# Four fused layers on eight cores: z passes reordered, the graph bias and the token choice as fp32r products, the end stored in two halves, and new places for the small steps

## The chip, the cores and the metric

The kernel runs on all 8 cores of one Trainium2 chip. Each core has its own TensorE (PE), VectorE (DVE), ScalarE (ACT), GpSimd (POOL) and SyncE (SP). Nothing is exchanged between the cores: each has 8 of the 64 graphs. The metric is the device time of the slowest core in microseconds (us).

## The reference

There are 64 graphs of 128 tokens with 128 features. Four layers follow each other, each added to x and each fed with a layer normalisation of x:

```python
x = x + gnn0(layernorm(x), adj)   # h = (1+eps)*x + adj@x; relu(h@W1 + b1)@W2 + b2, hidden width 256
x = x + ffn0(layernorm(x))        # gate x@Wg + bg, the two best of 8 experts, each gelu(x@W1+b1)@W2+b2, hidden width 256
x = x + gnn1(layernorm(x), adj)   # 5 groups among the first 25 tokens; normalised adjacency, two graph convolutions with relu, softmax(fusion_w)
x = x + ffn1(layernorm(x))        # router, softmax of the two best of 8 experts, gelu(x@w1+b1)@w2+b2, hidden width 128
```

The fourth layer's experts see the layer-normalised tokens, and their sum is added to these tokens first. Everything is fp32 at the ends.

## The kernel before

**Tiling.** A core keeps its 8 graphs in SBUF, tokens on the partitions (x, 128 x 128 each), features on the partitions where a product needs it (xt). The first graph layer and the first expert layer work on four groups of two graphs. The second graph layer touches 25 tokens of each graph only. So the other 103 tokens of each graph are packed into 2 x 3 full blocks (kind 1, "packs"), which go through the last expert layer early. The 25-token rests form two blocks (kind 2) that come last.

**The loop.** 56 steps: 4 groups x 8 experts (256 columns, two hidden halves), 2 packs x 8 experts (384 columns), and 8 experts for the rests (256 columns). In a step PE makes z, the first expert product, for the step i, and y, the second one, for step i - 2. ScalarE applies gelu to z. VectorE adds y times the token's weight to the sum ("accumulation", L552) for step i - 3. There are two z banks, three y banks and eight hidden buffers.

**Precision.** z is a product of parts: the tokens and the weights are both split into a high part, rounded to fp32r, and a low rest, and z = w_hi xt_hi + w_hi xt_lo + w_lo xt_hi in three fp32r passes (L807 to L809). ScalarE makes the high parts (L395), VectorE the low ones (L632, L745). y, the graph layers' products and their bias are full fp32; the trace shows each such product as two pieces. The scores (L893, L894) and the expert biases' mix (L908) are fp32r products.

**The small steps.** All else is placed beside the loop by four tables (PE_PLACES, ACT_PLACES, DVE_PLACES, POOL_PLACES). An entry gives a step's name, its group, the loop's iteration (-1 is ahead of the loop) and the place in the iteration: on PE 0 and 1 lie around the first half of y, 2 and 3 around the second. Engines run their own lists in order and wait by semaphores. The names: *agg0* is adj @ normalised x (L842), *hid0* its hidden layer (L849), *x1* bias and second product (L861, L868), *xt* the transposes (L881), *score* the router, *rows* and *b2mix* the chosen experts' bias, *block_turn*, *block_tok* ("token choice", L921), *agg1*, *hid1*, *supp_t*, *supp*, *conv*, *fuse* the second graph layer, *warm* products on zeros whose output nobody reads, made ahead of the loop.

**The end.** The last accumulation (step 55) is done in two instructions, one for each of the two rest blocks. SyncE waits for both and stores both with one DMA (L387, L388); then it waits for each of the three stores on a semaphore of its own.

## Time and profile before

| what | value |
|---|---|
| median of 3 runs | 124.14 us (124.12 to 124.16) |
| profiled execution, its own time | 124.12 us |
| its span, slowest core (6) | 122.3 us |
| spans of the 8 cores | 121.8 to 122.3 us |
| granted TensorE clock, all cores | 1.00 |
| PE busy | 116.8 us (96%), 900 instructions |
| weight loads (PEld) | 109.0 us (89%) |
| DVE busy | 92.8 us (76%), 381 instructions |
| ACT busy | 58.6 us (48%) |
| POOL busy | 19.1 us (16%) |
| HBM read, written | 6.79 MB, 0.52 MB |

The chain of waits is the sequence of work that ended last, followed back from the last instruction. A row of it has the start, the time and the work. An engine's instructions in order of time are merged where they repeat (x4 is four in a row); the bracket behind a row tells how long the engine was idle before it and what ended that. Matmuls overlap, so that their busy time is longer than their spacing; in the chain only the part that counts is given. A line number points into the kernel before.

### The profile page before, as it was taken

To read this page: it belongs to the slowest core of one execution; us is meant where nothing else is said; L and a number is where in the kernel's file an instruction comes from. 1 tells how busy PE (TensorE), PEld (TensorE's weight loads), DVE (VectorE), ACT (ScalarE), POOL (GpSimd) and SP (SyncE) were. 2 spreads that over 40 slices of the span, in tenths; PEclk is the share of its full clock that TensorE was granted. 3 is DMA by queue.
4 is the path that set the end of the run, shared out by engine and by line. 5 is a ranking of instruction groups with operands and counts; after the bars stand their busy time and mean duration, and the time that the engine had idled before them with its cause. 6 is when DMAs were issued, how large, how long until landed. Compare 5 with 4: busy or idle time off the path is not lost.

```text
span 122.3 us, 2667 instructions; the slowest of 8 cores (121.8 to 122.3 us)
## 1 busy us (share of the span) xinstructions
PE 116.8 (96%) x900; PEld 109.0 (89%) x900; DVE 92.8 (76%) x381; ACT 58.6 (48%) x128; POOL 19.1 (16%) x32
## 2 busy tenths in 40 slices
PE   6989999999999999999999999999999999999890
PEld 4658699799989999999999999998999999999690
DVE  0556788999777895477717797949949999998992
ACT  4133459634753655555665546544550163343440
POOL 4320322200620200002000411002100500222000
PEclk9999999999999999999999999999999999999999
DMA  3999999840000000000000000000000001000011
GB/s 89 145 270 307 282 312 368 281 174 0 5 3 0 4 17 5 5 0 11 0 5 0 0 17 14 0 0 8 3 5 0 0 3 64 0 0 5 23 44 43
DMA packets 4807, 7.68 MB, mean 63 GB/s; under 512 B 579, under 2 KB 2906, under 8 KB 4666
## 3 DMA queue, kind: packets, MB, share of 16 engines
q1 hardware_dynamic: 4648, 7.42, 20.8%
q8 instruction: 7, 0.11, 0.5%
q10 hardware_dynamic: 146, 0.10, 0.2%
...
HBM read 6.79 MB, written 0.52 MB: 60 GB/s over the span
## 4 chain that ended last, share of the span: by engine, by line
PE 84%; DVE 7%; DMA 3%; POOL 2%; issue 2%; ACT 0%; DVEq 0%; POOLq 0%
PE y L829 34%; PE z L807 9%; PE z L809 9%; PE z L808 9%; DMA x_in<-in_x 3%; PE pa L950 2%; PE pa L868 2%; POOL rstd L492 2%; PE pa L849 1%; DVE out_r L552 1%; PE pa L861 1%; PE pb L941 1%; DVE normed L605 1%; PE pa L941 1%; PE pa L842 1%
## 5 line engine op out<-in xcount | busy, mean ns | idle before, releaser
L404 ACT ACTIVATE hid<-z,tiny 128x256 f32<-128x256 f32 (+1 forms) x88 | 42.9, 492 | 38.6 <-PE z L809 38.3
L829 PE MATMUL y<-stage,hid 128*128 128x128 f32 x384 | 58.1, 277 | 0.5 <-DVE out_r L552 0.5
L829 PEld LDWEIGHTS y<-stage,hid 128*128 128x128 f32 x384 | 51.3, 191 | 1.6 <-issue 0.9
L807 PE MATMUL z<-xt_hi,w_hi 128*128 128x256 f32 (+1 forms) x88 | 32.9, 374 | 0.0
L809 PE MATMUL z<-xt_hi,w_lo 128*128 128x256 f32 (+1 forms) x88 | 25.8, 293 | 0.0
L808 PE MATMUL z<-xt_lo,w_hi 128*128 128x256 f32 (+1 forms) x88 | 25.7, 292 | 0.0
L492 POOL TENSOR_TENSOR rstd<-var_eps,pow_half 128x2 f32<-128x2 f32 (+2 forms) x13 | 10.0, 766 | 60.5 <-DVE var_eps L599 60.5
L552 DVE SCALAR_TENSOR_TENSOR x<-y,weights,x 128x128 f32<-128x128 f32 x58 | 17.5, 345 | 2.4 <-PE y L829 2.2
L808 PEld LDWEIGHTS z<-xt_lo,w_hi 128*128 128x128 f32 x88 | 16.9, 192 | 0.0
L807 PEld LDWEIGHTS z<-xt_hi,w_hi 128*128 128x128 f32 x88 | 16.9, 192 | 0.0
L809 PEld LDWEIGHTS z<-xt_hi,w_lo 128*128 128x128 f32 x88 | 16.6, 189 | 0.0
L552 DVE SCALAR_TENSOR_TENSOR out_r<-y,weights,out_r 128x128 f32<-128x128 f32 x48 | 13.8, 344 | 0.3
L984 PE MATMUL y<-warm 128*128 128x256 bf16 x46 | 8.4, 350 | 1.1 <-DVE warm L777 1.1
L984 PEld LDWEIGHTS y<-warm 128*128 128x128 bf16 x46 | 5.6, 123 | 2.8 <-DVE warm L777 1.1
L594 DVE BATCH_NORM_STATS2 stats<-x_in 128x6 f32<-128x128 f32 x8 | 1.9, 284 | 3.5 <-DMA x_in<-in_x 3.5
L552 DVE SCALAR_TENSOR_TENSOR out_c<-y,weights,out_c 128x128 f32<-128x128 f32 x16 | 4.4, 344 | 0.2 <-PE y L829 0.2
L504 POOL TENSOR_TENSOR power<-pow_base,exponent 128x3 f32<-128x3 f32 (+1 forms) x3 | 2.4, 802 | 13.7 <-DVE exponent L654 13.7
L745 DVE TENSOR_TENSOR w_lo<-stage,w_hi 128x512 fp32r<-128x512 f32 x6 | 4.1, 688 | 0.0
L498 POOL TENSOR_TENSOR out_r<-x_full,normed 128x384 f32<-128x384 f32 x2 | 2.4, 1189 | 10.0 <-DVE normed L605 10.0
L395 ACT ACTIVATE w_hi<-stage 128x512 fp32r<-128x512 f32 x6 | 3.7, 621 | 0.0
L605 DVE TENSOR_SCALAR normed<-x_in,mean_var,rstd 128x128 f32<-128x128 f32 x8 | 2.4, 343 | 1.7 <-POOL rstd L492 1.7
L597 DVE BATCH_NORM_AGGREGATE mean_var<-stats 128x2 f32<-128x6 f32 x26 | 3.2, 166 | 0.5
...
## 6 DMA issues: line engine op xcount, KB each, us to landing
...
x_in<-in_x SPq DMA_DIRECT2D x4, 128.0 KB, 5.0
adj<-in_adj SPq DMA_DIRECT2D x4, 128.0 KB, 5.1
b_diag<-in_b_diag SPq DMA_DIRECT2D x1, 384.0 KB, 9.0
out_rest<-out_r SPq DMA_DIRECT2D x2, 192.0 KB, 1.9
g_w<-in_g_w SPq DMA_DIRECT2D x2, 128.0 KB, 4.2
...
```

Source lines behind the costliest of these rows:

```text
L395: return nc.scalar.activation(dst, src, ACT.Copy)
L404: nc.scalar.activation(hid[:, q % HID_RING, 0:w], z[q % Z_RING][:, 0:w], ACT.Gelu, bias=bias)\
L492: nc.gpsimd.tensor_tensor(rstd[k][:, at], var_eps[k][:, at], pow_half[:, 0:at.stop - at.start], ALU.pow)\
L552: return V.scalar_tensor_tensor(out=to, in0=y[i % Y_RING][rows, j * P:(j + 1) * P], scalar=weights[kind][rows, n, 0, j, e:e + 1], in1=src[ ...
L597: V.bn_aggr(mean_var[k][:, b, :], stats[k][:, b, :]).then_inc(ln[k]["moments"], 1)
L605: last = V.tensor_scalar(normed[k][:, b, :], src[:, b, :], mean_var[k][:, b, 0:1], rstd[k][:, b:b + 1], ALU.subtract, ALU.mult)
L745: V.tensor_tensor(w_lo[:, at], stage[:, i, :], w_hi[:, at].bitcast(F32), ALU.subtract)\
L807: mm(dst, w_hi[:, cols], xt_hi[kind][:, span], start=True, stop=False)
L808: mm(dst, w_hi[:, cols], xt_lo[kind][:, span], start=False, stop=False)
L809: mm(dst, w_lo[:, cols], xt_hi[kind][:, span], start=False, stop=True).then_inc(s["z_ready"], 1)
L829: last = mm(y[i % Y_RING][:, j * P:(j + 1) * P], hid[:, q % HID_RING, j * P:(j + 1) * P], stage[:, piece, at:at + P], start=(c == 0), stop ...
L984: mm(y[1][:, 0:2 * P], warm[:, 0:P], warm[:, :], start=True, stop=True)
```

## The change

- The three z passes are now w_hi xt_hi, w_lo xt_hi, w_hi xt_lo. For the first z of a group, the wait for xt_lo stands ahead of the third pass, that for xt_hi ahead of the first.
- The bias of the first graph layer was a product of one row of ones with the bias in fp32. Now it is one fp32r product over two rows, the bias's high part and its rest. ScalarE rounds two copies of the row, VectorE makes the two-row tile with three small instructions (*bias*).
- The token choice multiplied the normalised adjacency with a selector in fp32 (two products). Now the adjacency is split into a high and a low fp32r part and the selector copied as fp32r (*sel*, *block_high* on ScalarE, *block_rest* on VectorE), four products.
- In the last step the second half of y has a bank of its own, and the first half is announced when it is done. The last store is two DMAs, one for each rest block, and all stores count on one semaphore.
- The tables are new. The statistics' semaphore is merged with that of the moments. A store semaphore array and two unused signals are gone.

```diff
--- before.py
+++ after.py
@@ -76,44 +76,46 @@
...
-    ("agg0", 2, 0, 3), ("score0", 0, 1, 0), ("hid0", 2, 1, 3), ("xt0", 1, 3, 0), ("rows0", 0, 3, 0),
+    ("score0", 0, 0, 3), ("warm", 11, 0, 3), ("hid0", 2, 1, 1), ("rows0", 0, 2, 1), ("b2mix0", 0, 2, 3),
...
@@ -382,12 +395,12 @@
             for m in range(PACKS):
                 sp.wait_ge(s["acc_done"], 2 * L1_END[m])
                 sp.wait_ge(ex[1]["b2_done"], m + 1)
-                sp.dma_start(outs[0][:, ms(m), :], out_r[:, ms(m), :]).then_inc(stored[m], 16)
-            sp.wait_ge(s["acc_done"], 2 * len(STEPS))
+                sp.dma_start(outs[0][:, ms(m), :], out_r[:, ms(m), :]).then_inc(s["stored"], 16)
             sp.wait_ge(ex[2]["b2_done"], 1)
-            sp.dma_start(outs[1], out_c[:, :, :]).then_inc(stored[PACKS], 16)
-            for n in range(PACKS + 1):
-                sp.wait_ge(stored[n], 16)
+            for h in range(PACKS):
+                sp.wait_ge(s["acc_done"], 2 * len(STEPS) - 1 + h)
+                sp.dma_start(outs[1][:, h, :], out_c[:, h, :]).then_inc(s["stored"], 16)
+            sp.wait_ge(s["stored"], 16 * 2 * PACKS)

         @block_ctx.scalar
...

+            def sel_copy(_):
+                act.wait_ge(s["middle_loaded"], 16)
+                copy(sel_whole[:, :, :], sel_pack[:, :, :]).then_inc(s["sel_whole"], 1)
+
+            def block_high(_):
+                act.wait_ge(s["norm_t_done"], 1)
+                copy(norm_t_hi[:, :, :], norm_t[:, :, :]).then_inc(s["norm_t_hi"], 1)
+
...
+            act.wait_ge(s["ones_set"], 1)
+            copy(ones_r[:, :], ones[:, :]).then_inc(s["ones_r_set"], 1)
+            act.wait_ge(s["b2_row_loaded"], 16)
+            copy(b2_row_hi[:, :], g0_b2[:, :]).then_inc(s["b2_row_hi"], 1)
             run_beside(steps, ACT_BESIDE, -1, 0)
             for i in range(len(STEPS)):
...

+            def last_part(i, part):
+                return i == len(STEPS) - 1 and part == 1
+
             def acc(i, part):
                 kind, n, e = STEPS[i]
                 g = BLOCKS[kind][n]
                 if i:
                     dve.wait_ge(s["acc_done"], 2 * i - 1 + part)
+                if last_part(i, part):
+                    dve.wait_ge(s["y_done"], i + 2)
                 if part == 0:
...
@@ -614,6 +645,14 @@
                 dve.wait_ge(adj_loaded[n], 16)
                 V.scalar_tensor_tensor(out=adj[:, gs(n), :], in0=wide(ident[:, :], 1, SIZE), scalar=eps_col[:, 0:1],
                                        in1=adj[:, gs(n), :], op0=ALU.mult, op1=ALU.add).then_inc(s["adj_done"], 1)
+
+            def bias_rows(_):
+                dve.wait_ge(s["b2_row_hi"], 1)
+                link = chain(dve, s["b2_row_step"], 0)
+                link(V.tensor_tensor(b2_row_lo[:, :], g0_b2[:, :], b2_row_hi[:, :].bitcast(F32), ALU.subtract))
+                link(V.tensor_scalar(b2_row_lo[:, :], b2_row_lo[:, :], ident[0:2, 1:2], None, ALU.mult))
+                V.scalar_tensor_tensor(out=b2_row[:, :], in0=b2_row_hi[:, :].bitcast(F32), scalar=ident[0:2, 0:1],
+                                       in1=b2_row_lo[:, :], op0=ALU.mult, op1=ALU.add).then_inc(s["b2_row_step"], 1)

             def gate_rest(_):
                 dve.wait_ge(s["gate_w_hi"], 1)
...
+            def block_rest(_):
+                dve.wait_ge(s["norm_t_hi"], 1)
+                V.tensor_tensor(norm_t_lo[:, :, :], norm_t[:, :, :], norm_t_hi[:, :, :].bitcast(F32), ALU.subtract)                    .then_inc(s["norm_t_lo"], 1)
+
             def hid1_half(c):
                 dve.wait_ge(s["hid1_ps"], c + 1)
...
@@ -794,7 +837,7 @@
                 q, w = FIRST_CHUNK[i] + c, width(kind, n)
                 chunk = e * HALVES + c if kind == 0 else 2 * E + e
                 if e == 0 and c == 0:
-                    pe.wait_ge(ex[kind]["xt_lo"], n + 1)
+                    pe.wait_ge(ex[kind]["xt_hi"], n + 1)
                 done = SPLITS.index(chunk * P // PIECE) + 1
                 if done > split_seen[0]:
                     pe.wait_ge(s["w_lo_done"], done)
@@ -805,8 +848,10 @@
                 span = slice(at.start * P, at.stop * P)
                 dst = z[q % Z_RING][:, 0:w]
                 mm(dst, w_hi[:, cols], xt_hi[kind][:, span], start=True, stop=False)
-                mm(dst, w_hi[:, cols], xt_lo[kind][:, span], start=False, stop=False)
-                mm(dst, w_lo[:, cols], xt_hi[kind][:, span], start=False, stop=True).then_inc(s["z_ready"], 1)
+                mm(dst, w_lo[:, cols], xt_hi[kind][:, span], start=False, stop=False)
+                if e == 0 and c == 0:
+                    pe.wait_ge(ex[kind]["xt_lo"], n + 1)
+                mm(dst, w_hi[:, cols], xt_lo[kind][:, span], start=False, stop=True).then_inc(s["z_ready"], 1)

             def y_mm(i, part):
                 kind, n, e = STEPS[i]
@@ -821,14 +866,16 @@
                     pe.wait_ge(s["gelu_done"], FIRST_CHUNK[i] + halves)
                     if i >= Y_RING:
                         pe.wait_ge(s["acc_done"], 2 * (i - Y_RING + 1))
+                if part and i == len(STEPS) - 1:
+                    pe.wait_ge(s["acc_done"], 2 * (i - Y_RING + 2))
                 for j in part_blocks(g, part):
                     for c in range(halves):
                         chunk = e * HALVES + c if kind == 0 else 2 * E + e
                         q = FIRST_CHUNK[i] + c
                         piece, at = W1_PIECES + chunk * P // PIECE, chunk * P % PIECE
-                        last = mm(y[i % Y_RING][:, j * P:(j + 1) * P], hid[:, q % HID_RING, j * P:(j + 1) * P],
+                        last = mm(y_bank(i, part)[:, j * P:(j + 1) * P], hid[:, q % HID_RING, j * P:(j + 1) * P],
                                   stage[:, piece, at:at + P], start=(c == 0), stop=(c == halves - 1))
-                if part:
+                if part or i == len(STEPS) - 1:
                     last.then_inc(s["y_done"], 1)

             def agg0(n):
                 if n == 0:
-                    pe.wait_ge(s["ones_set"], 1)
-                    pe.wait_ge(s["b2_row_loaded"], 16)
+                    pe.wait_ge(s["ones_r_set"], 1)
+                    pe.wait_ge(s["b2_row_step"], 3)
                 pe.wait_ge(s["hid0_done"], n * HALVES + (HALVES if n else 1))
-                mm(bank[0][n][:, 0:GROUP_COLS].rearrange("p (b d) -> p b d", b=SIZE), ones[:, :], wide(g0_b2[:, :], 1, SIZE),
+                mm(bank[0][n][:, 0:GROUP_COLS].rearrange("p (b d) -> p b d", b=SIZE), ones_r[:, :], wide(b2_row[:, :], 1, SIZE),
                    start=True, stop=False)
                 pe.wait_ge(s["hid0_done"], n * HALVES + HALVES)
                 if n == 0:
@@ -915,11 +962,13 @@
                 last.then_inc(s["norm_ps"], 1)

             def block_tok(_):
-                pe.wait_ge(s["norm_t_done"], 1)
-                pe.wait_ge(s["middle_loaded"], 16)
+
+                pe.wait_ge(s["norm_t_lo"], 1)
+                pe.wait_ge(s["sel_whole"], 1)
                 for k in range(2):
-                    last = mm(pb[0:PACKED, k * 2 * P:(k + 1) * 2 * P].rearrange("t (a n) -> t a n", a=PACKS),
-                              sel_pack[:, k, 0:PACKED], norm_t[:, k::2, :], start=True, stop=True)
+                    dst = pb[0:PACKED, k * 2 * P:(k + 1) * 2 * P].rearrange("t (a n) -> t a n", a=PACKS)
+                    mm(dst, sel_whole[:, k, 0:PACKED], norm_t_hi[:, k::2, :], start=True, stop=False)
+                    last = mm(dst, sel_whole[:, k, 0:PACKED], norm_t_lo[:, k::2, :], start=False, stop=True)
                 last.then_inc(s["tok_ps"], 1)

             def agg1_mm(_):
         "g0_b1": v["L0_gnn_b1"].reshape(2, P).T,
-        "g0_b2": v["L0_gnn_b2"].reshape(1, P),
+        "g0_b2": np.broadcast_to(v["L0_gnn_b2"].reshape(1, P), (2, P)),
```

The tables' effect, at three places. First TensorE ahead of and at the start of the loop, before (*pa*, *pb*, *pc* are PSUM banks, *agg0_t* the aggregated group, *g0_w1* and *g0_w2* the graph layer's weights):

```order
L849 MATMUL pc<-agg0_t,g0_w1 128x256 x2
L984 MATMUL y1<-warm 128x256 x8
L881 MATMUL pa<-tiny,normed1 128x128 x2
L984 MATMUL y1<-warm 128x256 x2
L861 MATMUL pc<-g0_b2,ones 128x256
L868 MATMUL pc<-g0_w2,hid0_t 128x128 x4
L807 MATMUL z0<-xt_hi0,w_hi 128x256
L808 MATMUL z0<-xt_lo0,w_hi 128x256
L809 MATMUL z0<-xt_hi0,w_lo 128x256
```

And now, from the same row on:

```order
L896 MATMUL pc<-agg0_t,g0_w1 128x256 x2
L1033 MATMUL y1<-warm 128x256 x12
L908 MATMUL pc<-b2_row,ones_r 128x256
L915 MATMUL pc<-g0_w2,hid0_t 128x128 x4
L928 MATMUL pa<-tiny,normed1 128x128 x2
L1033 MATMUL y1<-warm 128x256 x4
L889 MATMUL pb<-adj,normed0 128x128 x2
L850 MATMUL z0<-xt_hi0,w_hi 128x256
L851 MATMUL z0<-xt_hi0,w_lo 128x256
L854 MATMUL z0<-xt_lo0,w_hi 128x256
```

The aggregation of group 2 (to *pb*) was behind the second z and is ahead of the first, x1 of group 1 (to *pc*) is ahead of the transpose, and two of the warming matmuls have left for a place behind the scores. In the rows ahead of these, the aggregation of group 1 went from behind x1 of group 0 to ahead of it:

```order
L896 MATMUL pb<-agg0_t,g0_w1 128x256
L889 MATMUL pc<-adj,normed0 128x128 x2
L908 MATMUL pa<-b2_row,ones_r 128x256
L915 MATMUL pa<-g0_w2,hid0_t 128x128 x4
```

Here the row to *pc* with *adj* stood behind the two to *pa* before.

Second, VectorE in the loop's first iterations. Before, the third split of the weights (*w_lo*) was ahead of the first accumulation (*x2*):

```order
L605 TENSOR_SCALAR normed1<-x1,mean_var1,rstd1 128x128 x2
L695 TENSOR_TENSOR b2_part<-b2_diag,b2_part 32x1024
L594 BN_STATS stats0<-x_in 128x6 x2
L597 BN_AGGR mean_var0<-stats0 128x2 x2
L599 TENSOR_SCALAR var_eps0<-mean_var0 128x2
L576 TENSOR_TENSOR x1<-pa,x1 128x256
L745 TENSOR_TENSOR w_lo<-stage,w_hi 128x512
L552 SCALAR_TENSOR_TENSOR x2<-y0,weights0,x1 128x128
L615 SCALAR_TENSOR_TENSOR adj<-tiny,eps_col,adj 128x256
```

Now it stands behind fuse's start (*fw_col0*, which reads the DMA of *middle*), the first accumulation and the statistics of group 1 (*stats1*):

```order
L734 TENSOR_TENSOR b2_part<-b2_diag,b2_part 32x1024
L794 TENSOR_REDUCE fw_col0<-middle 128x1
L795 TENSOR_SCALAR fw1<-middle,fw_col0 128x5
L606 TENSOR_TENSOR x1<-pa,x1 128x256
L582 SCALAR_TENSOR_TENSOR x2<-y0,weights0,x1 128x128
L625 BN_STATS stats1<-x1 128x6 x2
L628 BN_AGGR mean_var1<-stats1 128x2 x2
L630 TENSOR_SCALAR var_eps1<-mean_var1 128x2
L788 TENSOR_TENSOR w_lo<-stage,w_hi 128x512
L582 SCALAR_TENSOR_TENSOR x2<-y0,weights0,x1 128x128
```

What moved besides is the statistics of group 3 (*stats0*), to behind all of these.

Third, TensorE near the end, from the fuse product to the last scores, before:

```order
L829 MATMUL y2<-stage,hid 128x128 x3
L881 MATMUL pb<-tiny,normed4 128x128 x2
L807 MATMUL z1<-xt_hi1,w_hi 128x384
L808 MATMUL z1<-xt_lo1,w_hi 128x384
L809 MATMUL z1<-xt_hi1,w_lo 128x384
L829 MATMUL y0<-stage,hid 128x128 x3
L893 MATMUL pb<-gate_part,xt_hi2 128x16
```

And now:

```order
L876 MATMUL y1<-stage,hid 128x128 x3
L928 MATMUL pb<-tiny,normed4 128x128 x2
L850 MATMUL z0<-xt_hi1,w_hi 128x384
L851 MATMUL z0<-xt_hi1,w_lo 128x384
L854 MATMUL z0<-xt_lo1,w_hi 128x384
L876 MATMUL y2<-stage,hid 128x128 x3
L940 MATMUL pb<-gate_part,xt_hi2 128x16
```

Each is between a step's y and the next z, and now one step of the loop earlier: the y ahead of the transpose goes to bank *y1*, step 43's, and went to *y2*, step 44's.

## Rows read from the trace of the kernel before

**Rows 1.** The page, part 4: the chain that ended last, shares of the span.
```profile
PE 84%; DVE 7%; DMA 3%; POOL 2%; issue 2%; ACT 0%; DVEq 0%; POOLq 0%
```

**Rows 2.** Busy time by stretches: us, then each engine's busy us (instructions), clock, DMA.
```profile
16.00:113.00 97.00, 96.98 (x778) 93.81 (x778) 77.78 (x322) 50.07 (x109) 13.95 (x18) 1.00 0.12 39
...
16.00:40.00 24.00, 24.00 (x191) 22.62 (x191) 20.86 (x84) 13.99 (x33) 4.32 (x7) 1.00 0.43 138
```

**Rows 3.** The chain piece by piece: start us, us, what.
```profile
9.85 1.10 PE pa L868 x8
...
13.64 0.61 DVE normed L605 x2
...
14.73 0.22 PE y L984 x2
...
14.95 0.62 PE pc L861 x2
...
16.66 0.12 PE z L807
...
17.37 0.45 PE pb L842 x4
...
22.95 0.31 PE pa L908
...
83.57 0.86 PE pb L921 x4
...
106.28 0.67 PE y L829 x6
...
107.47 0.67 PE y L829 x6
```

**Rows 4.** VectorE's instructions in order of time, core 6: start us, us, what.
```profile
9.01 0.60 DVE L605 TENSOR_SCALAR normed<-x_in,mean_var,rstd 128x128 f32<-128x128 f32 x2 [0.81 <-POOL rstd L492]
...
23.76 0.69 DVE L745 TENSOR_TENSOR w_lo<-stage,w_hi 128x512 fp32r<-128x512 f32 x1
```

**Rows 5.** The same on core 5.
```profile
9.75 0.60 DVE L605 TENSOR_SCALAR normed<-x_in,mean_var,rstd 128x128 f32<-128x128 f32 x2 [0.81 <-POOL rstd L492]
```

**Rows 6.** ScalarE's instructions in order of time, core 6.
```profile
19.48 1.05 ACT L395 ACTIVATE b_part<-b_diag 96x1024 fp32r<-96x1024 f32 x1
```

**Rows 7.** SyncE's issues in order of time, and then DMAs: KB each, us to landing.
```profile
8.49 0.64 SPq L358 DMA_DIRECT2D b_diag<-in_b_diag  x1
...
11.11 0.61 SPq L362 DMA_DIRECT2D middle<-in_middle  x1
...
b_diag<-in_b_diag SPq DMA_DIRECT2D x1, 384.0 KB, 9.0
...
out_rest<-out_r SPq DMA_DIRECT2D x2, 192.0 KB, 1.9
...
middle<-in_middle SPq DMA_DIRECT2D x1, 133.0 KB, 8.8
...
out_core<-out_c SPq DMA_DIRECT2D x1, 128.0 KB, 1.7
```

**Rows 8.** VectorE's instructions in order of time, core 6, two late stretches.
```profile
76.83 0.18 DVE L671 TENSOR_TENSOR chosen<-order,sorted_order 128x24 f32<-128x24 f32 x1
...
92.49 0.59 DVE L730 TENSOR_TENSOR hid<-pa,late_in 128x424 f32<-128x424 f32 x1
...
93.47 0.60 DVE L730 TENSOR_TENSOR hid<-pb,late_in 128x424 f32<-128x424 f32 x1
...
96.91 0.94 DVE L671 TENSOR_TENSOR chosen<-order,sorted_order 128x24 f32<-128x24 f32 x1
...
110.44 0.18 DVE L648 TENSOR_REDUCE score<-pb 128x16 f32<-128x32 f32 x1
...
118.49 1.64 DVE L552 SCALAR_TENSOR_TENSOR out_c<-y,weights,out_c 128x128 f32<-128x128 f32 x6 [0.19 <-PE y L829]
```

**Rows 9.** TensorE's instructions in order of time, core 6, at the end.
```profile
114.06 0.68 PE L829 MATMUL y<-stage,hid 128*128 128x128 f32 x4 [0.46 <-DVE out_r L552]
```

48 lines of the change are left out of this document (28 added, 20 removed), and 64 rows, old and new, of tables (ACT_PLACES, DVE_PLACES, PE_PLACES, POOL_PLACES).

## The prediction

> **What bounds the kernel now.** I read the page's chain first, then busy time by stretches, then the chain piece by piece, and last the single engines at the places that the change touches. PE holds 84% of the chain that ends last [rows 1]. From 16 to 113 us it is busy 96.98 of 97.00 us [rows 2]. Adding up the chain's pieces for that stretch gives about 96.7 us of work (y of four pieces 0.45, z of 256 columns 3 x 0.12, and so on): nothing is hidden between them. So three things set the time: when the first z pass starts (16.66 on the slowest core, 6), how much PE does from there on, and the end, from about 110 us, where VectorE takes over. VectorE is full beside PE early on (20.86 of 24.00 us from 16 to 40 [rows 2]).
>
> The sum is made against the profiled execution: 124.12 us, span 122.3, 1.8 around it. The median of the runs is 124.14, the same.
>
> **The head.** Before, x1 of group 0 stood right behind the hidden layer: its bias, then eight pieces 9.85 + 1.10 = 10.95 [rows 3]. Now the aggregation of group 1 stands ahead of it. That one waits for VectorE's normalised group 1, 9.01 + 0.60 = 9.61 on core 6 [rows 4]; PE starts it at 9.65, 0.45 for four pieces (the same form at 17.37 [rows 3]), 10.10. The bias: 0.62 before (14.95 [rows 3]); as one fp32r pass of 256 columns on few rows the nearest row is the expert bias product, 64 rows and 256 columns, 0.31 (22.95 [rows 3]). A full-height z pass of 256 columns takes 0.12 (16.66 [rows 3]); that is the lower bound, 0.62 (no gain) the upper. I take 0.31, since few rows are what both have. Then x1 ends at 10.10 + 0.31 + 1.10 = 11.51, 0.56 late.
>
> The Trainium skill, "TensorE: Matmul & The Clock Gate", section "Why this matters for your kernels", says that a single matmul on 32 rows takes as long as one on 128. The row of 64 rows at 0.31 beside 0.12 speaks against it here; by the rule each bias would save 0.50 and not 0.31, three of them 0.6 us more.
>
> From x1's end to the first normalisation took 13.64 - 10.95 = 2.69 before; now to 14.2, and 0.6 for the two blocks: 14.8. Meanwhile PE: hidden layer of group 1, four fp32 pieces of 256 columns, 0.86 (the form at 83.57), until about 12.3; twelve warming matmuls at 0.11 (14.73, two in 0.22), 13.6; x1 of group 1 0.31 + 1.10, 15.0; the transpose of group 0 0.22, four warming matmuls 0.44, the aggregation of group 2 0.45: z starts at 16.1. ScalarE has made the high part by then, and the low part, which was wanted by the first pass, is now wanted 0.24 later by the third: the reordered passes keep this start from waiting for it and are worth nothing elsewhere, as PE shows no wait there. Head: 16.66 - 16.1 = 0.55 earlier. The three small VectorE operations that build the two bias rows lie in the hole in which it waits for x of group 1, some 0.6 of work in 0.63; without the hole they would cost 0.6 on the path.
>
> The new dependence has a price on other cores. On core 5 the same normalisation starts at 9.75 and not 9.01 [rows 5], so z there starts near 16.9. The time is that of the slowest core. Between nothing and the full 0.8 I take 0.4.
>
> **PE's work from the first z on.** Aggregation of group 2, now ahead of z: -0.45. Two warming matmuls, now behind it: +0.22. Biases of groups 2 and 3: 2 x 0.31 = -0.62 (bounds 0 and -1.0). Token choice: 0.86 for four pieces (83.57 [rows 3]), now four fp32r passes of 256 columns at 0.12: 0.47, -0.39. The new halves it needs (a ScalarE copy, a VectorE subtraction, each near 0.6, and a copy of the selector) stand ten steps ahead of it; ScalarE is half idle there. Sum -1.24.
>
> **ScalarE at the start.** The copy of the expert biases' high part, 1.05 us (19.48 [rows 6]), moves from behind the fourth gelu to behind the second. Its data are issued at 8.49 and land 9.0 later, 17.5 [rows 7], when it is reached: no DMA wait. But gelu 3 comes behind it, and with only two z banks the fifth z waits for that: 0.2 of a stall (bounds 0 and 1.0).
>
> **Around step 39.** Both hidden products of the second graph layer now stand together, then y, scores, y, and the next product. VectorE needs 93.47 - 92.49 = 0.98 for each half [rows 8] and hands the second over an estimated 0.15 late: +0.15 (0 to 0.5). Behind it VectorE does the choice of experts, for which PE comes back after 3.6 us. In the last such choice one operation took 0.94 [rows 8], against 0.18 in the choice before it. GpSimd was then in its residual. GpSimd's residual is now ahead of its power and done before, so the choice should take 3.0, in time. The Trainium skill, "SBUF — State Buffer", section "SBUF: two separate sides", says that GpSimd and a VectorE operation with two SBUF inputs hold a shared port pair exclusively, the loser waiting for the whole instruction; by that rule the two rows agree, and 0.76 of this wait goes.
>
> **The end.** From the last choice at 110.44 to 118.49 + 1.64 = 120.13 VectorE is idle for 0.19 only [rows 8], and PE waits for it (0.46 at 114.06 [rows 9]). So the end is the choice's start plus 9.7 us of VectorE. Transpose and scores of the last stage now come one step earlier, 107.47 - 106.28 = 1.19 [rows 3], and their source, the fuse product, too, so the chain to them keeps its spacing. Three accumulations (0.26 each, 0.78) go from before the choice to behind it: VectorE would end 0.4 earlier than PE's lead alone gives. PE's two waits there (0.46, and about 0.3 behind the bias product) are what it can win. So VectorE's side gives 0.4, PE's 0.8. I take -0.7, since both lists, laid beside each other step by step, end within 0.6 of each other.
>
> The last accumulation gets a bank of its own and the store goes in halves. Both accumulations are back to back on VectorE anyway. 192 KB land in 1.9, 128 KB in 1.7 [rows 7], so 64 KB in an estimated 1.5, but the second issue may stand behind the first (0.3 on the queue): 0 (bounds -0.2 and +0.2).
>
> Sum: -0.55 + 0.4 - 1.24 + 0.2 + 0.15 - 0.7 = -1.74: **122.4 us**, own range 121.6 to 123.0.
>
> **The rivals.**
> - *All of it arrives* (the late x of group 1 costs nothing, the end gives 0.8, the store 0.2): 124.12 - 0.55 - 1.24 - 1.0 = 121.3. For it: PE is the bound in every slice. Against: the sum above has two waits.
> - *The small orders give it back.* The chain of graph steps 39 to 42 is squeezed by half a step; if its three hand-overs (hidden, support, convolution) wait 0.5 more in all and the end gives nothing, 124.12 - 1.74 + 0.5 + 0.7 = 123.6, and 123.1 if only the end fails. For it: VectorE was late there before. Against: spacing in PE pieces is the same but for 0.6 us.
> - *No change*: the 1.2 us that VectorE gets on top (bias rows 0.6, low part of the adjacency 0.6) and the squeezed chain (0.5) all stand on PE's path: 124.12 - 1.74 + 1.7 = 124.1. For it: 20.86 of 24.00. Against: 3.1 us are free there, and the second 0.6 lies elsewhere.
> - *Slower*: on VectorE the third w split now stands behind fuse's start, which waits for the DMA of "middle", behind b2's addition, the first accumulation and a statistics. Before it started at 23.76 with 1.2 us to spare [rows 4]; by my count it now ends at 23.6, with 0.7 to spare before z of step 4. "middle" lands at 11.11 + 8.8 = 19.9 [rows 7] and is wanted at 20.7. Each microsecond past 20.7 + 0.7 stops PE for as long; from a landing at 23.4 the gain is gone, and at 24.0 the time is 124.7. For it: VectorE has no room there. Against: the loads are issued in the same order as before.
> - The reordered passes need not show at all: then the head keeps its value, as the low part comes in time.
>
> **How the numbers follow.** Forecast 0.55; all of it 0.12; given back 0.20; no change 0.06; slower 0.07. What a measurement of this kernel can tell from no change is about 0.2%, 0.25 us. Faster 0.87, same 0.06, slower 0.07. The range takes in the first case and all of the given-back one: 121.2 to 123.7.
>
> **What would show it.** In the changed profile: the bias pieces at 0.31 (0.12 or 0.6 if wrong); the first z at 16.0 to 16.9; token choice at about 0.47; PE without idle time from there to step 45, but for 0.2 near 19 us; the last choice starting 2 to 3 us before 110.44; VectorE full behind it. Wrong would be a PE wait over 0.5 us near 24 us or near 90, or a last choice later than 109.

## The result, and the profile after

The changed kernel takes 123.37 us (median of 10 runs, 122.83 to 123.78), the kernel before 124.12 in the same session (10 runs, 123.96 to 124.33). The ratio is 0.9939 (95% interval 0.9925 to 0.9952), that is 0.75 us less where 1.7 less was forecast. In a later session on another chip the same file gave 1.0000 (0.9979 to 1.0021), 124.33 against 124.23 us: its gain changes from session to session, which the forecast did not see at all. Ratios and medians are of the fast runs alone; left out are those in which a whole die was slowed down and those over 1.5% above the fastest of their kernel, while counts of runs, as in "5 of 12", take in all.

The profiled execution of the changed kernel took 123.78 us, its span 122.0 on core 3. The spans of the cores, which were alike before (121.8 to 122.3), now lie apart:

```profile
core 0: 120.7 us, clock 1.000
...
core 3: 122.0 us, clock 1.000
...
core 6: 121.4 us, clock 0.997
```

The page's part 4, the chain that ended last. Where [rows 1] had 84% PE, a transfer has come in:

```profile
PE 73%; DMA 8%; DVE 6%; SPq 6%; issue 2%; ACT 1%; DVEq 0%
```

Busy time by stretches on core 3, and then on core 0 (us, then busy us and instructions of PE, PEld, DVE, ACT, POOL, then clock, DMA share, GB/s). PE had no idle time in [rows 2]; now core 3 has 1.23 us before 80 us, and core 0 none; both have 0.18 behind it:

```profile
16.00:80.00 64.00, 62.77 (x521) 60.74 (x520) 48.33 (x202) 37.76 (x86) 8.53 (x10) 1.00 0.17 55
80.00:113.00 33.00, 32.82 (x251) 31.77 (x250) 29.60 (x124) 13.29 (x28) 5.40 (x7) 1.00 0.03 8
```
```profile
16.00:80.00 64.00, 64.00 (x532) 62.10 (x531) 49.79 (x206) 38.65 (x87) 8.52 (x10) 1.00 0.17 53
```

I split each core's span at three points that the rows give: the start of the first z (by its record, which stands 0.24 ahead of the start that the chain gives it), the start of the last choice of experts, and the end of VectorE's last addition. From there to the end of the span it is 2.2 us in every kernel. "No wait" is core 0, on which ScalarE did not wait for b_diag, the operand of its copy for the expert biases.

| profiled execution | first z, mean (latest) | to the last choice | to VectorE's end | mean span (longest) |
|---|---|---|---|---|
| before | 16.08 (16.42) | 94.02 on all cores | 9.69 | 122.0 (122.3) |
| changed | 16.05 (16.37) | 91.68 no wait, 93.11 core 3, mean 92.14 | 10.71 | 121.1 (122.0) |
| changed, second session | 16.81 (18.50) | 91.63 to 92.63, mean 92.01 | 10.73 | 121.8 (123.1) |

So the first z comes no earlier, the work behind it is 1.32 shorter on a core without a wait (103.71 - 102.39), and the wait costs up to 1.43 (93.11 - 91.68).

**The head.** VectorE on core 0 before, and then after:

```profile
5.48 0.60 DVE L605 TENSOR_SCALAR normed<-x_in,mean_var,rstd 128x128 f32<-128x128 f32 x2 [0.60 <-POOL rstd L492]
6.46 0.49 DVE L594 BATCH_NORM_STATS2 stats<-x_in 128x6 f32<-128x128 f32 x2 [0.37 <-DMA x_in<-in_x]
...
8.24 0.60 DVE L605 TENSOR_SCALAR normed<-x_in,mean_var,rstd 128x128 f32<-128x128 f32 x2 [0.81 <-POOL rstd L492]
```
```profile
5.52 0.60 DVE L636 TENSOR_SCALAR normed<-x_in,mean_var,rstd 128x128 f32<-128x128 f32 x2
6.04 0.27 DVE L652 TENSOR_TENSOR b_row_lo<-g_b,b_row_hi 2x128 f32<-2x128 f32 x1
6.35 0.28 DVE L653 TENSOR_SCALAR b_row_lo<-b_row_lo,tiny 2x128 f32<-2x128 f32 x1
6.66 0.34 DVE L654 SCALAR_TENSOR_TENSOR b_row<-b_row_hi,tiny,b_row_lo 2x128 fp32r<-2x128 f32 x1
6.93 0.47 DVE L625 BATCH_NORM_STATS2 stats<-x_in 128x6 f32<-128x128 f32 x2
...
8.86 0.60 DVE L636 TENSOR_SCALAR normed<-x_in,mean_var,rstd 128x128 f32<-128x128 f32 x2 [0.59 <-POOL rstd L517]
```

The bias rows take 0.9 and fill a hole of 0.37: the statistics start 0.47 later, the normalisation 0.62. The hole is 0.37 to 1.63 wide on the eight cores. TensorE on core 0 after:

```profile
9.52 0.71 PE L889 MATMUL pc<-adj,normed 128*128 128x128 f32 x4 [1.02 <-DVE normed L636]
10.16 0.38 PE L908 MATMUL pa<-b_row,ones_r 2*128 2x256 f32 x1
10.47 1.16 PE L915 MATMUL pa<-g_w,hid_t 128*128 128x128 f32 x8
```

The aggregation of group 1 waits for that normalisation and x1 of group 0 stands behind it: its pieces start at 10.47 and not at 9.28. Over the eight cores this start is 0.67 to 1.25 later, 1.0 in the mean. PE stands still for 1.02 us on seven cores (0.64 on core 3), where it did for 0.22. The bias goes from 10.16 to 10.47, 0.31 as forecast.

**The wait for b_diag.** ScalarE and then TensorE on core 3, and the DMA itself on core 3 and on core 0 (KB, us to landing). It landed after 9.0 in [rows 7]:

```profile
18.79 1.06 ACT L408 ACTIVATE b_part<-b_diag 96x1024 fp32r<-96x1024 f32 x1 [1.31 <-DMA b_diag<-in_b_diag]
...
20.35 0.36 PE L850 MATMUL z<-xt_hi,w_hi 128*128 128x256 f32 x1 [1.23 <-ACT hid L417]
...
b_diag<-in_b_diag SPq DMA_DIRECT2D x1, 384.0 KB, 10.1
```
```profile
b_diag<-in_b_diag SPq DMA_DIRECT2D x1, 384.0 KB, 7.4
```

**The end.** VectorE on core 0: the operation of the choice of experts that took 0.94 [rows 8], and then the last stage:

```profile
94.40 0.18 DVE L710 TENSOR_TENSOR chosen<-order,sorted_order 128x24 f32<-128x24 f32 x1
...
113.11 0.61 DVE L582 SCALAR_TENSOR_TENSOR out_c<-y,weights,out_c 128x128 f32<-128x128 f32 x2
114.00 0.42 DVE L606 TENSOR_TENSOR out_c<-pb,out_c 128x256 f32<-128x256 f32 x1 [0.28 <-DVE out_c L582]
114.47 2.16 DVE L582 SCALAR_TENSOR_TENSOR out_c<-y,weights,out_c 128x128 f32<-128x128 f32 x8
116.81 1.64 DVE L582 SCALAR_TENSOR_TENSOR out_c<-y,weights,out_c 128x128 f32<-128x128 f32 x6 [0.18 <-PE y L876]
```

The slow `chosen` is gone, and the last choice starts at 107.74 there and not at 110.44. Behind it stand 9.69 + 0.78 for three accumulations, and a pause of 0.28 that was not there; the measured stretch is 10.71.

### The profile page after: what moved, and what is told of

The parts are those of the page before. It is cut to its first block, busy times and chain, and to the rows that moved or that the text cites. A ratio compares the mean times of both kernels' runs of the same rounds, so it can differ in the third digit from the quotient of the medians.

```text
span 122.0 us, 2668 instructions; the slowest of 8 cores (120.6 to 122.0 us)
## 1 busy us (share of the span) xinstructions
PE 115.7 (95%) x896; PEld 108.8 (89%) x896; DVE 93.5 (77%) x385; ACT 59.7 (49%) x132; POOL 18.7 (15%) x32
## 4 chain that ended last, share of the span: by engine, by line
PE 73%; DMA 8%; DVE 6%; SPq 6%; issue 2%; ACT 1%; DVEq 0%
PE y L876 32%; PE z L850 9%; DMA b_diag<-in_b_diag 8%; PE z L854 8%; PE z L851 8%; DVE out_r L582 2%; SPq L357 2%; PE pa L999 2%; SPq L354 2%; DVE out_c L582 2%; SPq L353 1%; PE pb L990 1%; PE pa L990 1%; PE pa L915 1%; PE pb L915 1%
## 5 line engine op out<-in xcount | busy, mean ns | idle before, releaser
L671 DVE TENSOR_TENSOR xt_lo<-pc,xt_hi 128x384 fp32r<-128x384 f32 (+1 forms) x3 | 1.5, 510 | 3.2 <-ACT xt_hi L408 3.2
## 6 DMA issues: line engine op xcount, KB each, us to landing
b_diag<-in_b_diag SPq DMA_DIRECT2D x1, 384.0 KB, 10.1
```

## The experiments

In each session the kernel before ran beside the others; its median was 124.0 to 124.3 in all of them. The five sessions of experiments ran on five chips, so a time is best compared with those of its own session or by its ratio. "Clock 0.986" counts runs in which at least one core shows a granted clock of 0.986 or less over its span; what that is comes with bias_later.

**Is it the wait for b_diag?** dma_early issues that DMA ahead of three others; act_late puts ScalarE's copy one gelu later.

```diff
+            sp.dma_start(b2_diag[:, :, :], a["b2_diag"]).then_inc(s["b2_loaded"], 16)
             load_piece(W1_PIECES + 1)
             load_piece(2)
...
-            sp.dma_start(b2_diag[:, :, :], a["b2_diag"]).then_inc(s["b2_loaded"], 16)
```
```diff
-    ("agg0", 2, -1, 0), ("b2", 0, 0, 3),
+    ("agg0", 2, -1, 0), ("b2", 0, 1, 1),
```

> The changed kernel, with the DMA of the expert biases (b2_diag) issued three pieces earlier in SyncE's queue and nothing else moved. Theory A, the landing: ScalarE's copy of these biases now stands where its data have not landed on some cores (up to 1.3 us of a wait, 1.2 us of it on TensorE), and the slowest core sets the time; then the wait is gone on all cores, TensorE waits for ScalarE's gelu there by no more than 0.1, the median falls from 123.37 by 0.6 to 0.9, to about 122.6, and the runs lie within 0.4 us instead of 1.0. Theory B, the orders: the new places lose their time elsewhere (graph chain near 90 us, VectorE at the end) and the wait is one core's accident; then 123.2 to 123.4.

> The changed kernel, with ScalarE's copy of the expert biases behind the third gelu instead of behind the second. Theory A, the landing: the copy is reached near 18.6 us, when nearly all cores have the data, and the third gelu no longer stands behind it, so the fifth z does not wait: 122.6 to 122.8. Theory B, the orders: 123.3. If only the DMA and not the place on ScalarE counts, this gains no more than the earlier DMA does; if the place counts by itself (0.2 in the prediction), it is 0.1 to 0.2 better in TensorE's idle time near 19 us on cores whose data are early.

Measured: dma_early 123.21, ratio 0.9941 (0.991 to 0.9972); act_late 123.65, 0.9982 (0.9946 to 1.0018). In dma_early's profile no core waits, and from the first z to VectorE's end it is 102.35 to 102.44 on all eight, where the changed kernel had 102.39 to 103.82, mean 102.85. So the wait is real, 0.46 on the mean core and 1.43 on the worst. The time did not follow: in 5 of 12 runs (7 of 12 for act_late) single cores show clock 0.986 or less and the run takes 124.6 or more. The other 7 of dma_early have a median of 123.03.

**The orders, and the cheaper operations.** old_tables is the changed kernel with all four order tables of before (the new steps added where they are needed). bias_fp32 has the old bias product and makes no bias rows.

```diff
-    ("hid0_end", 0, -1, 0), ("agg0", 1, -1, 0), ("x1", 0, -1, 0), ("hid0", 1, -1, 0), ("warm", 3, -1, 0),
+    ("hid0_end", 0, -1, 0), ("x1", 0, -1, 0), ("agg0", 1, -1, 0), ("warm", 3, -1, 0), ("warm", 4, -1, 0),
...
```
```diff
-ones_r[:, :], wide(b2_row[:, :], 1, SIZE),
+ones[0:1, :], wide(g0_b2[0:1, :], 1, SIZE),
```

> All new operations of the change (bias as one fp32r product, token choice in parts, reordered passes, end in halves) with the four tables of the kernel before; the new small steps stand at the nearest places (bias rows behind the first normalisation, selector and high part in iterations 27 and 29, low part in 31). Theory A: the operations are worth 0.31 for each of three to four biases and 0.39 for the token choice, 1.3 to 1.6: 122.5 to 122.8, below the changed kernel, since its copy does not wait for a landing. Theory B, the new tables lose by themselves even without the landing: the same 122.6 here, and the earlier DMA would not catch up with it. If the new tables are what brought the gain, this is above 123.4.

> The changed kernel with the graph bias as before (one row in fp32, no bias rows made). Each bias product takes two pieces and 0.62 instead of 0.31. Theory A: all four lie on TensorE's path, 123.37 + 1.1 to 1.25 = 124.5. Rival: the two ahead of the loop hide in waits there (for VectorE's first normalisations), then 123.37 + 0.6 = 124.0.

Measured: old_tables 123.02, 0.9912 (0.9899 to 0.9924), the best of the four that ran beside each other, with no clock under 0.996 in 5 runs. bias_fp32 125.10, 1.0069 (1.0044 to 1.0093), above both expectations, with clock 0.986 in 10 of 13 runs (the other three took 124.11 to 124.86). On cores at full clock its mean span is 122.0 against 120.84 for dma_early, but these two differ in more than the bias: bias_fp32 still waits for b_diag, and it lacks the pause of 0.28. By stretches of the two profiles, the first z comes at 16.86 against 16.20 in the mean, 0.66 for the two biases ahead of it. On a core without the wait it is 102.8 from there to VectorE's end against 102.4, and 0.24 more with the pause put on both, 0.65 for the two behind it. That makes 1.3 for four, where the forecast has 1.24. So the biases are worth what was forecast, and the new orders as a whole are worth nothing or less. In old_tables the first z comes at 15.51 in the mean, 0.57 before that of the kernel before (two biases, 0.62), and from there to VectorE's end it is 103.11 on most cores, 0.60 less (the other two biases, which leaves nothing for the token choice); but between 80 and 113 us its PE stands idle for 0.86, against 0.18 in the changed kernel's row above:

```profile
80.00:113.00 33.00, 32.14 (x247) 31.16 (x246) 29.69 (x122) 13.17 (x27) 5.36 (x7) 1.00 0.02 8
```

One half of the new order seemed bad and the other good, which the next kernel separates.

**The old head with the new rest.** old_head has the order of before up to step 3 on every engine. bias_later keeps the new order and moves the bias rows behind the normalisation.

```diff
-    ("hid0_end", 0, -1, 0), ("agg0", 1, -1, 0), ("x1", 0, -1, 0), ("hid0", 1, -1, 0), ("warm", 3, -1, 0),
...
-    ("x1", 1, -1, 0), ("xt0", 0, -1, 0), ("warm", 9, -1, 0), ("warm", 10, -1, 0), ("agg0", 2, -1, 0),
+    ("hid0_end", 0, -1, 0), ("x1", 0, -1, 0), ("agg0", 1, -1, 0), ("warm", 3, -1, 0), ("warm", 4, -1, 0),
...
+    ("warm", 9, -1, 0), ("warm", 10, -1, 0), ("xt0", 0, -1, 0), ("warm", 11, -1, 0), ("x1", 1, -1, 0),
+    ("agg0", 2, 0, 3), ("score0", 0, 1, 0), ("hid0", 2, 1, 3), ("rows0", 0, 3, 0), ("b2mix0", 0, 3, 2),
```
```diff
-    ("norm0", 0, -1, 0), ("bias", 0, -1, 0), ("stats0", 1, -1, 0),
-    ("eye", 1, 0, 1), ("norm0", 1, 0, 1),
+    ("norm0", 0, -1, 0), ("stats0", 1, -1, 0),
+    ("eye", 1, 0, 1), ("norm0", 1, 0, 1), ("bias", 0, 0, 1),
```

> The changed kernel with the order of the kernel before on every engine up to step 3 (x1 of group 0 ahead of the aggregation of group 1, the first z ahead of the aggregation of group 2), and the new order behind. Theory A, the new head order costs what the cheaper biases save: the first z starts near 15.5 and not 16.3 in the chain, the aggregation of group 2 (0.45) comes back behind it, two warming matmuls (0.22) do not, so 0.6 less on a core whose x lands early: 122.8. Theory B, the new head is worth having or indifferent (the gain is missing only through the wait for the expert biases on ScalarE and at the end): 123.3 to 123.6.

> The changed kernel with the three VectorE operations that build the bias rows moved from ahead of the statistics of group 1 to behind its normalisation. Theory A, they stand on the head's path on cores whose x of group 1 has landed (0.9 of work in a hole of 0.4 to 1.6): the statistics start at 6.3 to 6.5 and not 6.8 to 6.9 on those cores, the normalisation at 8.4 and not 8.8, the first z 0.4 earlier; on cores with a late landing nothing. The time, set by the slowest core, 0.1 to 0.3 less: 123.1. Theory B, the rows lie in a hole: no change, 123.35.

Measured: old_head 122.56, 0.9876 (0.9856 to 0.9897), 1.77 under the kernel before: this is the time that was forecast. bias_later 124.85, 1.0048 (1.003 to 1.0067), a miss for both theories. Its statistics did start earlier on cores with an early landing, but x1's bias, which needs the moved rows, now starts 0.92 behind the aggregation's first piece and not 0.64 (on core 0 the rows are ready at 9.99 and it starts at 10.09). And clock 0.986 came in 9 of 10 runs, and one such core is in its profile. Core 3, busy time by stretches, and TensorE in order of time:

```profile
8.00:12.00 4.00, 2.56 (x13) 1.85 (x12) 2.89 (x14) 1.81 (x4) 1.13 (x2) 0.90 0.85 274
12.00:16.00 4.00, 4.00 (x22) 3.23 (x21) 2.67 (x11) 1.13 (x3) 1.15 (x2) 0.67 1.03 292
16.00:20.00 4.00, 4.00 (x35) 3.72 (x34) 2.57 (x8) 1.88 (x6) 0.00 (x0) 1.00 1.04 316
```
```profile
9.96 0.71 PE L889 MATMUL pc<-adj,normed 128*128 128x128 f32 x4 [1.24 <-DVE normed L636]
10.87 0.35 PE L908 MATMUL pa<-b_row,ones_r 2*128 2x256 f32 x1 [0.20 <-issue]
11.15 2.04 PE L915 MATMUL pa<-g_w,hid_t 128*128 128x128 f32 x8
12.98 1.85 PE L896 MATMUL pc<-agg_t,g_w 128*128 128x256 f32 x4
...
18.40 0.36 PE L850 MATMUL z<-xt_hi,w_hi 128*128 128x256 f32 x1
```

PE pauses for 1.24 us ahead of the aggregation; a microsecond later the clock is at its lower level (1.2 GHz of 2.4: x1's eight pieces take 2.04 instead of 1.16, the hidden layer 1.85 instead of 1.03), and is back at 16 us. The first z comes at 18.40 where the other cores have 15.8 to 16.4.

**Does the pause do it?** later_filled is bias_later with four pairs of warming matmuls moved into the pause. after_again is the changed kernel once more.

```diff
-    ("hid0_end", 0, -1, 0), ("agg0", 1, -1, 0), ("x1", 0, -1, 0), ("hid0", 1, -1, 0), ("warm", 3, -1, 0),
-    ("warm", 4, -1, 0), ("warm", 5, -1, 0), ("warm", 6, -1, 0), ("warm", 7, -1, 0),
+    ("hid0_end", 0, -1, 0), ("warm", 3, -1, 0), ("warm", 4, -1, 0), ("warm", 5, -1, 0), ("warm", 6, -1, 0),
+    ("agg0", 1, -1, 0), ("x1", 0, -1, 0), ("hid0", 1, -1, 0), ("warm", 7, -1, 0),
```

> As bias_later, with four pairs of warming matmuls (8 x 0.11) moved from behind the hidden layer of group 1 to ahead of the aggregation of group 1, where PE stood idle for 0.5 to 1.24 us. Theory C, that pause lets the granted clock fall on single cores (core 3 of bias_later: idle 1.24, then clock 0.90 and 0.67 in the windows from 8 to 16 us, x1's eight pieces 2.04 instead of 1.16, z 2.1 late): with the pause filled no core shows a clock of 0.986 or less (bias_later: in 9 of 10 runs), and the time goes from 124.9 to about 123.2. Rival D, the fall comes of the cores' own state and not of the pause: as many cores at 0.986 as in bias_later, 124.9.

> The changed kernel itself, beside the others on one chip. By its first timing 0.9939 of the kernel before (123.4); theory C lets single cores fall to 0.986 in some runs here too (its pause is 1.0 us), and those runs are 1.3 to 1.7 longer; rival D the same share as in any kernel with its operations.

Measured: later_filled 123.88, 0.9973 (0.9945 to 1.0), clock 0.986 in none of 12 runs, where after_again and old_passes have it in 6 and 7 of 12 on the same chip. Theory C holds for the clock. The time fell by 1.0 and not by 1.7, since ScalarE's wait for b_diag is still there: from the first z to the last choice it is 91.67 to 93.28. after_again 124.33, 1.0000, clock 0.986 in 6 of 12 runs (median of the others 123.95); in its profile on cores 1 and 2. Core 1:

```profile
12.00:16.00 4.00, 4.00 (x20) 2.99 (x18) 3.24 (x13) 1.36 (x3) 0.72 (x1) 0.57 1.02 301
```
```profile
10.28 0.71 PE L889 MATMUL pc<-adj,normed 128*128 128x128 f32 x4 [1.89 <-DVE normed L636]
...
12.41 1.91 PE L896 MATMUL pc<-agg_t,g_w 128*128 128x256 f32 x4
...
18.50 0.36 PE L850 MATMUL z<-xt_hi,w_hi 128*128 128x256 f32 x1
```

x of group 1 landed late here, PE paused for 1.89, and z is 2 us late. In the same execution the pause was 1.00 to 1.30 on the six cores other than 1 and 2, and their clock stayed. The length of the pause alone does not decide it: the longest one in any profile, on core 2 of bias_fp32, was followed by no fall.

```profile
10.37 0.71 PE L885 MATMUL pc<-adj,normed 128*128 128x128 f32 x4 [1.90 <-DVE normed L632]
...
11.63 1.16 PE L911 MATMUL pa<-g_w,hid_t 128*128 128x128 f32 x8
```

**Which part of the head?** best is old_head with dma_early's edit and without one pair of warming matmuls ahead of the first z; best_again is the same file in another session. best_swap changes one thing in it.

```diff
-    ("warm", 9, -1, 0), ("warm", 10, -1, 0), ("xt0", 0, -1, 0), ("warm", 11, -1, 0), ("x1", 1, -1, 0),
+    ("warm", 9, -1, 0), ("warm", 10, -1, 0), ("xt0", 0, -1, 0), ("x1", 1, -1, 0),
```
```diff
-("x1", 0, -1, 0), ("agg0", 1, -1, 0), ("warm", 3, -1, 0)
+("agg0", 1, -1, 0), ("x1", 0, -1, 0), ("warm", 3, -1, 0)
```

> old_head with b_diag's DMA issued ahead of three weight pieces, and without the pair of warming matmuls (0.22) between the first transpose and x1 of group 1. Both stand on the path to the first z: 0.22 less, and on a core with a late landing 0.3 less: 122.3 against old_head's 122.56 (by ratio 0.986). Rival: without them the first z comes before its low part or the clock falls: 122.6 or more.

> best once more, as the base for the next three on one chip: 0.984 of the kernel before, 122.2, no core at a clock of 0.986.

> best with one swap on TensorE alone: the aggregation of group 1 stands ahead of x1 of group 0. Theory C (the swap makes the pause, and the pause the fall of the clock): PE idle about 1 us ahead of the aggregation (it waits for the normalisation at 8.6 to 9.5), x1 of group 0 ends about 1.2 later (11.1 and not 9.9), the first z 0.6 to 0.9 later, 0.986 on single cores in several runs, time 123.2 to 124.5. Rival D (the loss lies in the other orders of the head, on VectorE and ScalarE): within 0.3 of best_again, clock 0.996 or more.

Measured: best 122.20, 0.9837 (0.982 to 0.9854); best_again 122.27, 0.9858 (0.9842 to 0.9873); best_swap 124.13, 1.0017 (0.9995 to 1.0039), clock 0.986 in 10 of 12 runs. The swap alone costs 1.9 us, and most of that is the wait and not the clock: in its profile no core fell, and the first z is still 1.66 late in the mean (16.96 against 15.30); the two runs without clock 0.986 took 123.87 and 123.97. Here the aggregation waits for *adj*, which the old VectorE order makes behind the normalisation, so this swap costs more than the changed kernel's, where *adj* is made ahead of it. TensorE on core 0, best_again and then best_swap:

```profile
9.02 1.16 PE L915 MATMUL pa<-g_w,hid_t 128*128 128x128 f32 x8
10.12 0.68 PE L889 MATMUL pc<-adj,normed 128*128 128x128 f32 x4
```
```profile
9.61 0.68 PE L889 MATMUL pc<-adj,normed 128*128 128x128 f32 x4 [1.35 <-DVE adj L646]
10.53 1.16 PE L915 MATMUL pa<-g_w,hid_t 128*128 128x128 f32 x8
```

**How long may the pause be?** best_pause drops two more pairs, ahead of the first transpose.

```diff
-    ("warm", 9, -1, 0), ("warm", 10, -1, 0), ("xt0", 0, -1, 0),
+    ("xt0", 0, -1, 0),
```

> best without two of the pairs of warming matmuls (4 x 0.11) ahead of the first transpose, where PE waits 0.30 for VectorE's normalisation: its pause there is then 0.74. They stand before a wait, so by themselves they cost and bring nothing. Theory C with a pause of 1.0 as too long: if 0.74 is short enough, time and clock as in best (ratio 0.985, no core at 0.986 or less); if it is too long, single cores at 0.986 and 1.3 more. I expect the first with 0.6.

Measured: 122.14, 0.9849 (0.9833 to 0.9866), no clock under 0.995 in 4 runs of 8 cores, with this pause (0.73 to 0.74 on all cores; core 0):

```profile
13.47 0.44 PE L928 MATMUL pa<-tiny,normed 128*128 128x128 f32 x2 [0.74 <-DVE normed L636]
```

**The small orders behind the head.** best_tables is best with the old orders behind step 3 too.

```diff
-    ("x1", 2, 3, 3), ("xt0", 1, 5, 2), ("agg0", 3, 6, 0), ("hid0", 3, 6, 2), ("xt0", 2, 8, 2),
+    ("xt0", 1, 3, 0), ("rows0", 0, 3, 0), ("b2mix0", 0, 3, 2), ("x1", 2, 3, 3), ("agg0", 3, 5, 0),
...
```

> best with the old orders on all engines behind step 3 too. PE stood idle 0.85 us between 80 and 113 us in old_tables and 0.18 in old_head, so the new small orders are worth 0.6 to 0.7: 122.8 to 122.9. Rival: the end is VectorE's and the orders bring nothing: 122.2.

Measured: 123.07, 0.9919 (0.9907 to 0.9931), against best_again's 122.27 in the session: the new orders there are worth 0.8. From the first z to VectorE's end it is 103.25 against 102.49.

**The token choice.** tok_fp32 takes it back to one fp32 product (two halves, without the three steps that prepare the parts) in the changed kernel, best_tok in best.

```diff
-                    mm(dst, sel_whole[:, k, 0:PACKED], norm_t_hi[:, k::2, :], start=True, stop=False)
-                    last = mm(dst, sel_whole[:, k, 0:PACKED], norm_t_lo[:, k::2, :], start=False, stop=True)
+                    last = mm(dst, sel_pack[:, k, 0:PACKED], norm_t[:, k::2, :], start=True, stop=True)
```

> The changed kernel with the token choice as one fp32 product of two halves again (no copy of the selector, no high and low half of the adjacency). Theory A (forecast), 0.86 instead of 0.47 on PE with nothing hiding it: +0.39, 123.75. Theory B, VectorE and not PE sets the time behind step 36, so the token choice is hidden and two VectorE and ScalarE operations fewer are worth as much: within 0.1, 123.35.

> best with the token choice as one fp32 product of two halves. Theory V (the aggregation behind it waits for VectorE's normalisation, 86.81 + 0.35 = 87.16, in both kernels: 87.21 and 87.23): within 0.1 of best_again. Forecast's theory (nothing hides it): +0.39.

Measured: tok_fp32 123.88, 0.9969 (0.9952 to 0.9985), with the changed kernel itself not in that session; best_tok 122.49, 0.9869 (0.9856 to 0.9882), 0.22 over best_again. VectorE and then TensorE on core 0 behind the token choice, in after_again and in tok_fp32:

```profile
86.81 0.35 DVE L636 TENSOR_SCALAR normed<-x2c,mean_var,rstd 128x128 f32<-128x128 f32 x1
...
87.21 1.13 PE L978 MATMUL pb<-norm_tok,normed 100*128 100x256 f32 x4
```
```profile
86.83 0.35 DVE L636 TENSOR_SCALAR normed<-x2c,mean_var,rstd 128x128 f32<-128x128 f32 x1
...
87.23 1.13 PE L977 MATMUL pb<-norm_tok,normed 100*128 100x256 f32 x4
```

The product takes 0.56 in the one and 0.86 in the other (83.81 to 84.37, 83.90 to 84.76; 0.30 apart, not 0.39), and the aggregation that follows starts at the same time: it waits for VectorE's normalisation. best_tok says the same: from the first z to the last choice 92.03, and 92.02 in best_again. Its 0.22 lie behind the choice, 10.71 against 10.47: the pause of 0.28 ahead of L606, which is in some kernels (the changed one, best_tok) and not in others (tok_fp32, best), the same on all eight cores. What decides it I did not find.

**The passes and the end.**

```diff
                 mm(dst, w_hi[:, cols], xt_hi[kind][:, span], start=True, stop=False)
-                mm(dst, w_lo[:, cols], xt_hi[kind][:, span], start=False, stop=False)
...
+                mm(dst, w_hi[:, cols], xt_lo[kind][:, span], start=False, stop=False)
+                mm(dst, w_lo[:, cols], xt_hi[kind][:, span], start=False, stop=True).then_inc(s["z_ready"], 1)
```
```diff
-            for h in range(PACKS):
-                sp.wait_ge(s["acc_done"], 2 * len(STEPS) - 1 + h)
-                sp.dma_start(outs[1][:, h, :], out_c[:, h, :]).then_inc(s["stored"], 16)
+            sp.wait_ge(s["acc_done"], 2 * len(STEPS))
+            sp.dma_start(outs[1], out_c[:, :, :]).then_inc(s["stored"], 16)
```

The first is old_passes, the second, with the last y in its old bank, old_end (in the changed kernel) and best_end (in best).

> The changed kernel with the z passes in the order of the kernel before (high by high, high by low, low by high). By the forecast the reordering is worth nothing but at the start, where the low part is now wanted 0.24 later: here the first z's second pass waits for it, 0.1 to 0.15 more, 123.5. Rival: the order of passes costs nothing at all: equal to after_again within 0.05.

> The changed kernel with the end of the kernel before: the last y in the same bank, the second output stored in one piece after the last accumulation. Theory A (forecast), the halves are worth nothing: 0 (-0.2 to +0.2), 123.35. Theory B, the first half's store is out of the way and 64 KB land 0.3 sooner than 128 KB: 123.7 here. PE's last wait (0.3 behind the bias product) stays in both.

> best with the end of the kernel before (the last y in one bank, the second output stored in one piece). Forecast: 0 (-0.2 to +0.2); ratio 0.985 as best. Rival: the halves are worth the 0.3 by which a piece of 64 KB lands sooner than one of 128 KB: ratio 0.987 to 0.988.

Measured: old_passes 124.67, 1.0018 (0.9995 to 1.0041), beside after_again's 1.0000 (0.9979 to 1.0021), both with cores at 0.986 in half of the runs; among runs without, the medians are 124.03 and 123.95. No difference that can be told, and the traces settle it: on core 0 the first three passes start at 16.11, 16.34 and 16.45 in old_passes, and at 16.06, 16.26 and 16.38 in the changed kernel. The second pass, which wants the low part, does not wait; the expected 0.1 to 0.15 is not there. old_end 124.22, 0.9995 (0.9976 to 1.0014), which for the same reason settles nothing. best_end 121.94, 0.983 (0.9815 to 0.9844), beside best_pause's 122.14: from VectorE's end to the span's end it is 2.19 in the mean and 2.24 there, so one store is 0.05 the shorter end, within what the forecast called nothing, and the rest of the 0.2 lies in the first z (15.14 and 15.30), where the edit does nothing. best_end is the fastest kernel run: 2.1 us under the kernel before.

## Why the prediction was wrong

Forecast was 1.74 less, measured 0.75. That TensorE is the bound, and that the cheaper biases on it count in full, holds. The head, the token choice and ScalarE's copy failed, each by the path or wait that the forecast gave it. That old_head came out at 1.77 is luck: its terms are others (the first z 0.52 earlier, 1.21 less behind it).

| term of the sum | forecast | measured |
|---|---|---|
| the head, with the late x of group 1 | -0.55 + 0.4 | -0.03 on the mean core; some +2 on a core whose clock falls |
| PE's work behind it, without the token choice | -0.85 | biases as forecast (1.3 for four), the rest by the sum: -1.32 = -0.85 - 0.71 + 0.24 |
| token choice | -0.39 | 0 |
| ScalarE's copy for the expert biases | +0.2 | +0.46 mean, 0 without a wait, up to 1.43 |
| step 39 and the end | +0.15 - 0.7 | -0.76 (best_tables against best_again), and +0.24 by the new pause |
| store in halves | 0 | 0 |

The differences are 0.12 + 0.39 + 0.26 + 0.03 (0.24 - 0.21) = 0.80 on the mean core. Its span went down by 0.87 (122.01 to 121.14), where the sum had 1.74; 0.07 are not placed. The remaining 0.12 between 0.87 and the 0.75 of the medians is that the slowest of eight counts, and the eight now lie apart.

- *The head.* The step that failed is "the three small VectorE operations ... lie in the hole in which it waits for x of group 1". I read the hole on cores 6 and 5 (0.63 and 1.63), where x of group 1 landed late; on core 0 it is 0.37 and on core 4 0.40. I also measured the gain against core 6 alone, 16.66, whose first z was the latest of eight. All cores compared, the aggregation ahead of x1 puts x1's start back by 1.0 in the mean (1.19 on core 0, 0.85 on core 6) and not 0.56, and eats the two biases' 0.62. On core 6 the normalisation came when forecast (9.02), but from the aggregation's start to the bias it is 0.64 on all cores and not the 0.45 taken from a row inside the loop. The sum of the head has a slip besides: from 11.51 its pieces add up to 16.2 and not 16.1. That PE pauses there stood in my own numbers (x1's bias could start at 9.85 - 0.62 = 9.23, the aggregation at 9.65, on core 5 another 0.74 later), and I gave the pause no price but the delay. On the first chip no core's clock fell in 10 runs, on the second in 6 of 12. In the traces pauses of 1.24, 1.71 and 1.89 us came before the three falls, but on most other cores pauses of 1.00 to 1.90 came before none. The Trainium skill, "TensorE: Matmul & The Clock Gate", section "Why this matters for your kernels", names idle gaps between bursts of matmuls as what takes the clock back to its lower level. The three falls agree with that, and the runs with the pause filled (0 of 12) do too.
- *The biases.* 0.31 per bias, as taken from the row of 64 rows: 10.16 to 10.47, and some 1.3 for four in bias_fp32. The Trainium skill's rule in that same section, that a single matmul on 32 rows takes as long as one on 128, would have made it 0.12; the measured spacing of 0.31 decides against that price for this product.
- *The token choice.* The step "the new halves ... stand ten steps ahead of it", so nothing hides the 0.39, missed what stands behind it. From 83.97 to 86.67 VectorE has no pause, its normalisation follows at 86.81 behind GpSimd's power (86.23 + 0.55), and the next product waits for that. The size was off as well, 0.30 for 0.39.
- *ScalarE's copy.* "land 9.0 later, 17.5 ..., when it is reached: no DMA wait" took one landing of one core for all. They vary by 2.7 us between cores in the changed kernel (7.4 and 10.1), and by 1.1 in the kernel before (8.7 to 9.8). The bound of 1.0 which I gave this term was for another reason and too small.
- *The end and the small orders.* Near enough (0.55 for both terms, 0.76 measured, 0.8 in time), until the pause of 0.28 took 0.24 back. The third w split ended at 23.63 on core 0, as counted (23.6); the rival "slower" has nothing for it (its prices are also off by its own rule: with 0.7 to spare behind 20.7, a landing at 24.0 makes 125.0 and not 124.7). `chosen` took 0.94 beside GpSimd's residual and 0.18 once that was out of its way. The Trainium skill's rule in "SBUF — State Buffer", section "SBUF: two separate sides", that GpSimd and a VectorE operation with two SBUF inputs hold a shared port pair exclusively, agrees with that.
- *The range* (121.2 to 123.7) held the first session's time by luck, through the rival "small orders give it back" (123.1 to 123.6). That rival was wrong in its mechanism: the small orders gave most of the gain.
- *The reordered passes* are worth nothing, in the head too.
